# Windowed attention: two chunks of lead instead of three, and query loads issued by SyncE instead of ScalarE

### What does this kernel compute?

```python
q = (x @ Wq + bq).reshape(b, s, NUM_HEADS, HEAD_DIM).transpose(0, 2, 1, 3)
k = (x @ Wk + bk).reshape(b, s, NUM_KV_HEADS, HEAD_DIM).transpose(0, 2, 1, 3)
v = (x @ Wv + bv).reshape(b, s, NUM_KV_HEADS, HEAD_DIM).transpose(0, 2, 1, 3)
kp = jnp.pad(k, ((0, 0), (0, 0), (HALF, HALF), (0, 0)))
vp = jnp.pad(v, ((0, 0), (0, 0), (HALF, HALF), (0, 0)))
idx = jnp.arange(s)[:, None] + jnp.arange(WINDOW)[None, :]
k_win, v_win = kp[:, :, idx], vp[:, :, idx]
qg = q.reshape(b, NUM_KV_HEADS, REPEATS, s, HEAD_DIM)
scores = jnp.einsum('bgrsd,bgswd->bgrsw', qg, k_win)
probs = jax.nn.softmax(scores, axis=-1)
out = jnp.einsum('bgrsw,bgswd->bgrsd', probs, v_win)
```

### Which lines change?

```diff
--- before.py
+++ after.py
@@ -2176,7 +2176,7 @@
     KEYS = BLOCK + window
     PAIRS = CHUNKS * CT
     SLOTS = stacks.SLOTS
-    LEAD, LOADED = 3, 4
+    AHEAD = 4
     with ExitStack() as ctx:
         s = Scope(nc, ctx, name)
         vs = [s.sb(f"vs{i}", [P, SEQ_TILES, 2, BLOCK]) for i in range(2)]
@@ -2213,6 +2213,10 @@
                         .then_inc(row_ready[n % 2], 16)
                 if n % PARTS == 0 and n + PARTS < CHUNKS:
                     stacks.load_keys(sp, n // PARTS + 1)
+                if AHEAD <= n + AHEAD < CHUNKS:
+
+                    wait(sp, s2_ready, 4 * (n + AHEAD - SLOTS + 1))
+                    stacks.load_queries(sp, n + AHEAD)
                 if n in (1, 5):
                     stacks.load_values(sp, 2 + n // 4)
 
@@ -2273,10 +2277,10 @@
                                             probs[pair % 2][:, q // 2, :, at:at + BLOCK], start=True, stop=True)
                 last.then_inc(pv_done, 1)
 
-            for n in range(-LEAD, CHUNKS + 1):
+            for n in range(-2, CHUNKS + 1):
                 for j in range(4):
-                    if n + LEAD < CHUNKS:
-                        pass1(n + LEAD, j)
+                    if n + 2 < CHUNKS:
+                        pass1(n + 2, j)
                     if 0 <= n < CHUNKS:
                         pass2(n, j)
                     if j == 1 and 0 <= 2 * n - 1 < PAIRS:
@@ -2307,12 +2311,12 @@
                 v.wait_ge(out_turned, pair + 1)
                 nc.vector.reciprocal(rsum[pair % 2][:], turned[pair % 2][:, :, HD:HD + 1]).then_inc(inverted, 1)
 
-            for n in range(-LEAD, CHUNKS + 1):
+            for n in range(-2, CHUNKS + 1):
                 for j in range(4):
-                    if n + LEAD < CHUNKS:
-                        maximum(n + LEAD, j)
-                    if j == 0 and 0 <= n + LEAD - 1 < CHUNKS:
-                        turn_maximum(n + LEAD - 1)
+                    if n + 2 < CHUNKS:
+                        maximum(n + 2, j)
+                    if j == 0 and 0 <= n + 1 < CHUNKS:
+                        turn_maximum(n + 1)
                     if j == 1 and 0 <= 2 * n - 1 < PAIRS:
                         turn(2 * n - 1)
                     if j == 3 and 0 <= n < CHUNKS:
@@ -2353,28 +2357,20 @@
                 nc.gpsimd.tensor_tensor(rows, turned[pair % 2][:, :, 0:HD], rsum[pair % 2][:].to_broadcast([P, PER, HD]),
                                         ALU.mult).then_inc(normed, 1)
 
-            for n in range(-LEAD, CHUNKS + 1):
+            for n in range(-2, CHUNKS + 1):
                 if 0 <= n < CHUNKS and n % PARTS == 0:
                     copy_v(n // PARTS)
                 if 0 <= 2 * n - 1 < PAIRS:
                     normalise(2 * n - 1)
                 if 0 <= n < CHUNKS:
                     normalise(2 * n)
-                if n + LEAD < CHUNKS:
-                    cut_maximum(n + LEAD)
+                if n + 2 < CHUNKS:
+                    cut_maximum(n + 2)
 
         @block.scalar
         def _(act):
-            def ask(chunk):
-                wait(act, s2_ready, 4 * (chunk - SLOTS + 1))
-                stacks.load_queries(act, chunk)
-
-            ask(LOADED)
             for unit in range(CHUNKS * 4):
                 pair = unit // 2
-                chunk = unit // 4 + SLOTS - 1
-                if unit % 4 == 0 and LOADED < chunk < CHUNKS:
-                    ask(chunk)
                 if unit % 2 == 0:
                     wait(act, pv_done, pair - 1)
                 act.wait_ge(s2_ready, unit + 1)
```

### What did one profiled run look like?

The page is one execution under the profiler, slowest core; times in us unless marked ns, Lnnn a source line. Parts: engine busy times, 40 slices in busy tenths (PEclk is TensorE's granted clock), DMA queues, the critical chain, the costliest instruction groups (busy, mean ns, idle before and its releaser), DMA issues. The chain is left out here.

```text
span 4530.6 us, 106618 instructions
## 1 busy us (share of the span) xinstructions
PE 3978.4 (88%) x39260; PEld 2174.0 (48%) x39268; DVE 3387.8 (75%) x5857; ACT 2843.7 (63%) x4508; POOL 2065.0 (46%) x1885
## 2 busy tenths in 40 slices
PE   8899999887859842599999999999988999999888
PEld 4344444554637520244545445455453555555555
DVE  8899999565654469888888888885146888888586
ACT  3577777554443236688887888875124666667664
POOL 5122222331224559888888788885011222222312
PEclk9899999889978975799999999999998999999999
DMA  4211111015324434355555655654223212222100
GB/s 137 64 37 39 36 37 39 12 43 114 62 98 122 108 108 104 104 164 143 150 159 153 163 138 150 174 149 130 83 74 103 70 55 58 57 65 59 31 10 29
DMA packets 263622, 411.22 MB, mean 91 GB/s; under 512 B 52636, under 2 KB 139708, under 8 KB 263076
## 3 DMA queue, kind: packets, MB, share of 16 engines
q1 hardware_dynamic: 233480, 376.07, 29.4%
q0 software_dynamic: 6912, 18.88, 1.7%
q10 hardware_dynamic: 22848, 11.02, 1.2%
HBM read 351.85 MB, written 53.24 MB: 89 GB/s over the span
## 5 line engine op out<-in xcount | busy, mean ns | idle before, releaser
L992 DVE CUSTOM_DVE_ANT_0 banks<-banks,l3s_table 128x1024 f32<-128x1024 f32 x512 | 620.0, 1240 | 126.9 <-PE banks L912 121.7
L1073 ACT ACTIVATE l3s_probs<-banks 128x512 f32<-128x512 f32 x1024 | 542.4, 595 | 256.3 <-PE banks L912 139.0
L2688 POOL TENSOR_TENSOR l_dbx<-l_u,l_bc 128x1024 f32<-128x1024 f32 x256 | 602.8, 2355 | 178.6 <-DVE l_u L3093 62.0
L987 DVE TENSOR_REDUCE l0s_peak<-banks 128x1 f32<-128x1024 f32 x512 | 604.7, 1212 | 59.5 <-PE banks L912 59.1
L1073 ACT ACTIVATE l0s_probs<-banks 128x512 f32<-128x512 f32 x1024 | 536.1, 600 | 174.1 <-PE banks L912 172.4
L2698 POOL TENSOR_TENSOR l_ys<-l_ys,l_hc 128x1024 f32<-128x1024 f32 x232 | 547.3, 2359 | 40.7 <-DVE l_hc L3113 36.4
L2929 ACT ACTIVATE banks<-l_dt,l_decay 128x512 f32<-128x512 f32 x512 | 345.4, 686 | 218.7 <-DVE banks L3102 215.5
L2826 PE MATMUL banks<-l_ha,l_ring 128*128 128x512 f32 x1024 | 446.6, 593 | 0.1
L2826 PE MATMUL banks<-l_hb,l_ring 128*128 128x512 f32 x1024 | 442.9, 593 | 1.6 <-DMA l_ring<-in_l2f_stream 1.6
L912 PE MATMUL banks<-l3s_q_st,l3s_k_st 122*32 122x512 bf16 x4096 | 359.5, 385 | 32.4 <-issue 22.4
L3102 DVE TENSOR_TENSOR_SCAN banks<-banks,l_carry,l_dbx 128x512 f32<-128x512 f32 x256 | 329.4, 1288 | 76.0 <-ACT banks L2929 49.5
(11 more groups left out here) (499 smaller groups left out, 7271.8 us busy)
## 6 DMA issues: line engine op xcount, KB each, us to landing
l_bc<-l_bc_rows SPq DMA_DIRECT2D x256, 512.0 KB, 5.3
l_ring<-in_l2f_stream SPq DMA_DIRECT2D x176, 512.0 KB, 6.5
l3s_table<-bias_table SPq DMA_DIRECT2D x16, 960.0 KB
y_rows<-l1f_out_b SPq DMA_DIRECT2D x80, 128.0 KB
qk_parts<-l0q_q_parts SPq DMA_DIRECT2D x48, 128.0 KB
qk_parts<-l0q_k_parts SPq DMA_DIRECT2D x48, 128.0 KB, 2.4
l0s_q_st<-qk_parts SPq DMA_DIRECT2D x64, 96.0 KB
l0s_k_st<-qk_parts SPq DMA_DIRECT2D x64, 96.0 KB
```

The costliest lines, as they stand in the source:

```text
L987: nc.vector.tensor_reduce(out=peak[:, b % 2, t:t + 1], in_=s1[t % 2], axis=AX, op=ALU.max, negate=True).then_inc(s1_used, 1)
L992: nc.vector.tensor_tensor_reduce(out=s1[t % 2], in0=s1[t % 2], in1=rows, scale=1.0, scalar=LOW, op0=ALU.add, op1=ALU.max, accum_out=peak[: ...
L1073: nc.scalar.activation(columns(probs[b % 2][:, t, :], half * 512, (half + 1) * 512), scores, ACT.Exp, scale=scale).then_inc(s2_used, 1)
L2688: nc.gpsimd.tensor_tensor(dbx[:, at:at + 2], u[:, 2 * mh:2 * mh + 2], bc[:, load % BR, 0].unsqueeze(1).to_broadcast([P, 2, TB]), ALU.mult)\
```

### How fast was the old version?

| | |
|---|---|
| median of 3 executions | 4535.86 us (4532.35 to 4536.99) |
| the profiled execution | 4532.35 us, span 4530.6 us |
| whole span, busy: TensorE, VectorE, ScalarE, GpSimd | 88%, 75%, 63%, 46% |
| 1063 to 1222 us, the stage changed (159 us), busy | TensorE 139.07, VectorE 107.57, ScalarE 74.56, GpSimd 42.58 us |
| granted TensorE clock in that stage | 0.98 of full |
| issues of SyncE at the second chunk | four row stores 2.65 us; three key loads 1.88 us |

### Faster or slower?

New time over old: 1.0094, so slower.

The changed kernel takes 4574.82 us, median of 4 executions (4571.37 to 4579.72), against 4534.1 us for the kernel before, taken beside it: ratio 1.0094, 95% interval 1.0081 to 1.0108: 0.9% slower. The profiled execution has a span of 4574.5 us, 43.9 more than before. From the first pass 2 of the stage to that of its last chunk it is 185.3 us (1071.66 to 1257.00), before 144.8 (1071.37 to 1216.22): 40.5 of the 43.9 us lie there.

The account below looks back on a forecast made before the run. The prediction took the stretch to be bound by TensorE, one chunk every 4.42 us. Its terms, 12 - 6 + 5 + 1 = +12 us on 4535.9, gave about 4548 us, range 4533 to 4574.

Parts of the forecast that it names:

- the loop of 5.00 + 0.55 + 4.10 = 9.65 us: Two iterations at the short lead: pass 2 to cut 5.00, cut to turning 0.55, turning to pass 2 4.10 us.
- that term: Lead of two chunks in the steady state: 0.80 us short for each pair of iterations, over some 15 pairs 12 us.
- The 4.10 us from turning to pass 2: Time from turning a chunk's maxima to the first pass 2 that used the stored row, taken as 4.10 us.
- The 8.85 us: Time two iterations of the stage were taken to need before the change, against 9.65 us with the short lead.
- The strongest way to the other side: Row stores land sooner in the steady state, leaving only ScalarE's relief: 4526 us; faster by over 0.2% had chance 0.12.
- lateness: SyncE's added query issues overrun an iteration seven times, 8 us, some falling into existing waits: counted as 5 us lost.
- ScalarE's relief: Query load issues, 41 us, leave ScalarE; TensorE's pass 2 waited 11.2 us for it, at most that returns: 6 counted.
- 6.0 us of issues: SyncE at every fourth chunk: row stores 2.6, query issues 1.5, key issues 1.9 us; put at 1.1 over an iteration.
- The start: Start of the stage with the shorter lead: claimed to lose about 1 us more.

### Why was the prediction wrong: the right loop, but its legs taken without the traffic and at the full clock?

**What the measured slowdown comes from.** The lead of two chunks closes a loop: pass 2 of chunk n, its output turned and normalised, the cut of the maxima of chunk n+2 behind that in GpSimd's program, their turning, four stores, and only then pass 2 of chunk n+2. With the lead of three the store had an iteration to spare. The kernel before with the short lead alone, query loads left on ScalarE's queue, took 4581.81 us against 4535.66, ratio 1.0107 (1.009 to 1.0124); the whole change took 4574.82, ratio 1.0094 (1.0081 to 1.0108). The intervals overlap, so the lead alone is enough for all that the change costs. In the changed kernel TensorE waits 48.0 us for the stores of the maxima, before 4.9.

**The direction, and the loop as the mechanism: right.** The prediction said slower, and named the loop of 5.00 + 0.55 + 4.10 = 9.65 us for two iterations. With the short lead and the query loads cut to an eighth of their bytes, such a pair took 9.55 us where nothing disturbed it, 10.05 on average.

**The size of that term is the step that failed: 12 us forecast, 46 measured for the lead alone.** In the changed kernel it can be added up from the trace. From pass 2 of chunk 1 to pass 2 of chunk 31 the loop turns 15 times in 177.2 us, 11.81 us each and not 9.65. Two of its three legs were too short in the prediction.

- The store under traffic. The 4.10 us from turning to pass 2 were taken from the first chunk, where no query load was in the way. In the changed kernel this leg took 4.0 us in nine of the 15 turns and 6.3 to 9.5 in the other six, each right behind a key load: 81.1 us instead of 61.5, 19.6 more. Of these, 9.4 us pass before the first store is issued, behind the loads in SyncE's program; the rest is landing, up to 5.5 us after the last issue instead of 1.1. With the loads left on ScalarE's queue nothing stands ahead of these stores in SyncE's program, and still the same way took 5.5 to 6.3 us in every second chunk, and 3.97 again once the loads had run out. With an eighth of the bytes it was mostly 4.0, so the bytes in flight do this.
- The clock, which the prediction put at nothing. Behind a stall of 6.2 us the granted clock was 0.50 for 6 us. From pass 2 to the cut it is 5.01 us at the full clock, and 6.7 to 7.7 in six of the 15 turns, each right behind a stall of 2.8 to 6.3 us: 87.8 us instead of 75.0, 12.8 more. Behind a seventh stall, of 3.5 us, the clock stayed at 1.00 and the leg at 5.01. A wait that is counted once as idle time can so be paid for a second time. No run has the same stalls at the full clock; this part is read from the trace alone.
- What the loop was set against went wrong too, but the other way. The 8.85 us are one iteration of 4.42 us, twice. Over the whole stage the kernel before took 4.67 us an iteration, and for the chunks of these 15 turns 138.6 us, 9.24 a pair. A loop of 9.65 would have cost 6.1 us there, not 12. Without that misreading the forecast would have been further off still.

Together 6.1 + 19.6 + 12.8 = 38.5 us, of the 40.5 by which the stage grew. With the short lead alone the same two legs make it: over the 15 turns from chunk 0 to chunk 30, which took 186.8 us, the store's leg is 23.0 us and the leg up to the cut 19.1 us longer than in the prediction.

With an eighth of the bytes the short lead still costs 25.2 us (4546.85 against 4521.63 us), though its loop is near the forecast: the kernel with the long lead gets faster too, to 8.65 us a pair, and the loop keeps the other from following.

**The strongest way to the other side: it did not come.** It was that the stores land sooner in the steady state than at the start. They land as late or later.

**The query loads on SyncE: 5 us for lateness less 6 us for ScalarE's relief forecast.** Alone, at the long lead, the move costs 12.6 us (4548.24 against 4535.66). TensorE's new waits are 13.4 us at the start of pass 1, for the query loads themselves and not for the stores; 13 iterations between them are 9.2 us shorter in all, which may be the relief, and is more than eaten up. With the short lead pass 1 of a chunk comes one iteration later, the loads are there in time, and no such wait is left; the lateness sits in the stores instead, the 9.4 us above. TensorE's waits for ScalarE, 11.2 us before with the weight loads counted, are down to 0.7, but they are down to 1.5 with the short lead alone too, where ScalarE still issues the loads: TensorE waits for the stores in that time. So with the short lead no relief reached the end, and the move adds nothing that can be measured. The sum had a slip here as well: 6.0 us of issues are 1.6 over an iteration of 4.42, not 1.1. I first took the queue together with the lead for the cause of the large stalls; moving the key loads off SyncE moved the stalls by one chunk and left the time at 4576.87 us, and putting three small stores in SyncE's program beside the short lead left it at 4582.86.

**The start** was put at 1 us. The first iteration took 1.9 us longer, 8.17 against 6.24.

On queues the Trainium skill says (DMA: Bandwidth & Descriptors, Issuing engines are not separate DMA queues) that DMAs of any issuing engine run on the same 16 DMA engines and interleave. The runs agree: loads on ScalarE's queue delay stores on SyncE's, 5.5 to 6.3 us against 4.0.

On the clock the Trainium skill says (TensorE: Matmul & The Clock Gate, What's actually happening) that the throttled state is the default and activity releases it. The trace agrees: 0.50 for the 6 us behind the 6.2 us wait, then 1.00.

**The range** ended at 4574, 0.8 us short of the measured median; the forecast of +12 was under a third of the measured +40.7.

### What carries over to other kernels?

When a pipeline loses a stage of lead, write down the loop that this closes. If it is longer than what the busiest engine needs when nothing holds it up (3.96 us an iteration here), the loop sets the pace, and the cost is its length less what the old kernel takes on average over the whole stage (4.67 us an iteration here, not the 4.42 of one). Take each leg as it will be in the new kernel: the latency of a small store from a stretch in which the bulk loads are in flight, even if they are issued on another queue, and TensorE's own leg with the lower clock that can follow a stall. Here those two made 32 of the 38.5 us.

### What did the runs show of the hardware that was not expected?

- Four stores of 2 KB each reached pass 2 some 1.1 us after the last of their issues when no query load was in the way, and 2.6 to 3.5 us after it behind 384 KB of query loads a chunk on the other queue (chunks 10 to 26, even, with the short lead).
- The query loads slow the kernel before by 12.7 us although the profile puts no wait of TensorE down to them: 4.67 us an iteration over the stage against 4.29 with an eighth of the bytes. With whole loads issued by SyncE at the long lead, 13 iterations took 3.96 us, as with the small loads on ScalarE at their best. So neither the bytes alone nor ScalarE's issues alone stretch every iteration; how the two do it together was not settled.
